# The first six query units of a transformer layer in another order: three head pairs per token half

## What was changed

The first six query units become head pairs 0, 1 and 2 on the first 512 tokens, then the same pairs on the next 512 (before: pairs 0 and 1, twice). The first three weights stay in their places until both of their units are done. Tile 4 is turned behind unit 1, tiles 5 to 7 behind unit 2; from tile 8 on the tiles begin two units later, and one of them moves behind unit 16. GpSimd asks for weight 0 when x tile 2 has landed (before: tile 0), for weight 1 when tile 3 has landed (as before, its wait was on tile 3), and for weight 2 right after weight 1 (before: when tile 7 had landed). SyncE asks for the first rotation table before tile 4, and for tile 4 when weight 1 has landed (before: weight 0). ScalarE and VectorE get new lists for the beginning.

```diff
@@ -48,15 +48,16 @@
 def stage_order():
 
     seq = [("ln", i) for i in range(4)]
-    q = [(0, 0), (1, 0), (0, 1), (1, 1)] + [(p, t) for p in range(2, 8) for t in range(2)]
+    q = [(p, t) for t in range(2) for p in range(3)] + [(p, t) for p in range(3, 8) for t in range(2)]
     k = [(p, 4 * half + t) for half in range(2) for p in range(8) for t in range(4)]
-    nxt = 4
+    nxt = 8
     for u, (p, t) in enumerate(q + k):
         seq.append(("u", u, p, t))
-        if u < 2:
-            seq += [("ln", i) for i in ((4,), (5, 6, 7))[u]]
-            nxt = (5, 8)[u]
-        elif u >= 3 and u % 2 and nxt < 32 and (u < 16 or u >= 17):
+        if u == 1:
+            seq.append(("ln", 4))
+        elif u == 2:
+            seq += [("ln", 5), ("ln", 6), ("ln", 7)]
+        elif u >= 5 and (u % 2 or u == 16) and nxt < 32:
             seq.append(("ln", nxt))
             nxt += 1
     assert nxt == 32
@@ -149,8 +150,8 @@
 
 def weight_slot(u):
 
-    if u < 4:
-        return u % 2
+    if u < 6:
+        return u % 3
     if u < 16:
         return u // 2
     return 8 + (u - 16) // 4
@@ -158,8 +159,8 @@
 
 def weight_last(n):
 
-    if n < 2:
-        return 3 + n
+    if n < 3:
+        return 4 + n
     if n < 8:
         return 2 * n + 2
     return 16 + 4 * (n - 7)
@@ -390,13 +391,13 @@
     def _(sp):
         for i in range(8):
             if i == 4:
-                sp.wait_ge(w_in[0], 32)
+                sp.dma_start(out=csb[:, 0:1024], in_=csd[0]).then_inc(cs_in[0], 16)
+                sp.wait_ge(w_in[1], 32)
             sp.dma_start(out=xtile(i), in_=xt[i * 128:(i + 1) * 128, :]).then_inc(xpre_in[i], 16)
             if i == 0:
                 sp.dma_start(out=ident_b[:], in_=idb).then_inc(id_in, 16)
                 sp.dma_start(out=blkmask[:], in_=blk).then_inc(id_in, 16)
-        for t in range(2):
-            sp.dma_start(out=csb[:, t * 1024:(t + 1) * 1024], in_=csd[t]).then_inc(cs_in[t], 16)
+        sp.dma_start(out=csb[:, 1024:2048], in_=csd[1]).then_inc(cs_in[1], 16)
         for i in (8, 9):
             sp.dma_start(out=xtile(i), in_=xt[i * 128:(i + 1) * 128, :]).then_inc(xring_in[i % 2], 16)
 
@@ -524,8 +525,8 @@
 
         for n in range(24):
             s = n % 3
-            if n < 3:
-                gp.wait_ge(xpre_in[(0, 3, 7)[n]], 16)
+            if n < 2:
+                gp.wait_ge(xpre_in[2 + n], 16)
             if n >= 3:
                 gp.wait_ge(u_proj, weight_last(n - 3))
             src = wq[n] if n < 8 else wk[n % 8]
@@ -839,19 +840,20 @@
         rstd(3)
         turned(2)
         turned(3)
+        unit(0)
         rstd(4)
+        unit(1)
+        turned(4)
         rstd(5)
-        unit(0)
-        turned(4)
         rstd(6)
-        unit(1)
         turned(5)
         rstd(7)
         turned(6)
         turned(7)
+        unit(2)
         rstd(8)
         rstd(9)
-        for item in ORDER[10:]:
+        for item in ORDER[11:]:
             if item[0] == "ln":
                 turned(item[1])
                 if item[1] + 2 < 32:
@@ -982,20 +984,22 @@
         apply(3)
         stats(4)
         apply(4)
+        squares(0)
+        rotate(0, 0)
         stats(5)
         apply(5)
-        squares(0)
+        squares(1)
+        rotate(1, 0)
         stats(6)
         apply(6)
         stats(7)
         apply(7)
-        rotate(0, 0)
-        rotate(1, 0)
-        squares(1)
+        rotate(2, 0)
+        squares(2)
         stats(8)
         stats(9)
         apply(8)
-        for item in ORDER[10:]:
+        for item in ORDER[11:]:
             if item[0] == "ln":
                 i = item[1]
                 if i + 2 < 32:
```

## What the kernel has to compute

```python
xn = layernorm(x)                       # no gain, no offset
q, k, v = xn @ Wq.T, xn @ Wk.T, xn @ Wv.T
q, k = rope_interleaved(q), rope_interleaved(k)      # 16 heads, two halves of 64
o1, o2 = softmax(q1 @ k1.T / 8) @ v, softmax(q2 @ k2.T / 8) @ v
a = rmsnorm(o1 - lam * o2) * gamma * (1 - lambda_init)
h = silu((xn @ gate_w.T) * gate_s) * ((xn @ up_w.T) * up_s)
out = x + a @ Wo.T + (h @ down_w.T) * down_s
```

## Where the time went without the edit

| what | value |
|---|---|
| median of 3 runs | 3005.25 us |
| lowest and highest | 2929.49 and 3101.16 us |
| profiled execution, its time | 2929.48 us |
| profiled execution, span of the slowest core | 2927.9 us |
| TensorE busy | 2850.1 us, 97% of the span |
| ScalarE busy | 1570.8 us, 54% |
| VectorE busy | 871.3 us, 30% |
| share of TensorE in the chain that ended last | 93% |
| granted TensorE clock, mean of each core | 0.997 to 0.998 |

### Profiler output for the unedited kernel

One profiled execution on the slowest core, in us unless ns is written; L12 is line 12 of the kernel. 1 busy time (PEld: TensorE's weight loads), 2 busy tenths in 40 slices (PEclk: granted clock), 3 DMA queues, 4 the chain that ended last, 5 costly groups with the idle time before them and its releaser, 6 DMA issues.

```text
span 2927.9 us, 53128 instructions; the slowest of 8 cores (2920.2 to 2927.9 us)
## 1 busy us (share of the span) xinstructions
PE 2850.1 (97%) x20178; PEld 1449.2 (49%) x20552; DVE 871.3 (30%) x1496; ACT 1570.8 (54%) x1839; POOL 106.9 (4%) x209
## 2 busy tenths in 40 slices
PE   5999999999999999999999999999999999999999
PEld 2444444444444445555555555555555555555544
DVE  5555543320000003333333311223433333212121
ACT  3444443222111137777777756667777777766620
POOL 0000000000000000000000000000000000000000
PEclk9999999999999999999999999999999999999999
DMA  8764543341332122332432454552332333454467
GB/s 212 182 164 136 151 105 80 74 105 39 80 68 69 36 76 46 69 75 46 78 71 41 86 134 100 133 125 46 79 73 52 68 79 68 107 139 104 101 165 206
DMA packets 113775, 283.14 MB, mean 97 GB/s; under 512 B 11896, under 2 KB 52344, under 8 KB 107384
## 3 DMA queue, kind: packets, MB, share of 16 engines
q0 software_dynamic: 28800, 111.16, 22.5%
q1 hardware_dynamic: 84728, 168.55, 19.1%
HBM read 324.49 MB, written 66.32 MB: 133 GB/s over the span
## 4 chain that ended last, share of the span: by engine, by line
PE 93%; DMA 2%; issue 2%; DVE 1%; SPq 1%; ACT 0%; DVEq 0%; POOL 0%; ACTq 0%; POOLq 0%
PE ps_d L735 21%; PE ps_a L642 18%; PE ps_b L715 16%; PE ps_a L658 15%; PE ps_d L749 9%; PE ps_a L696 9%; PE ps_a L787 2%; PE ps_b L787 1%; DMA part<-pout 1%; PE ps_b L609 1%; DMA xpre<-xt 1%; DMA wring<-wq 1%; SPq L464 0%; SPq L493 0%; DVE bnst L933 0%
## 5 line engine op out<-in xcount | busy, mean ns | idle before, releaser
L902 ACT ACTIVATE eb<-ps_a,bias_sb 128x1024 bf16<-128x1024 f32 x1024 | 1084.2, 1110 | 446.4 <-PE ps_a L698 446.2
L735 PE MATMUL ps_d<-xn_all,wgu 128*128 128x512 bf16 x2641 | 627.6, 379 | 16.1 <-DVE ast L1081 6.0
L715 PEld LDWEIGHTS ps_b<-vt,eb 128*128 128x128 bf16 x8192 | 469.5, 98 | 197.8 <-issue 190.2
L642 PE MATMUL ps_a<-xn_all,wring 128*128 128x512 bf16 x2496 | 560.7, 381 | 6.8 <-ACT xn_all L815 3.5
L715 PE MATMUL ps_b<-vt,eb 128*128 128x129 bf16 x8192 | 553.7, 220 | 0.0
L658 PE MATMUL ps_a<-wvb,xn_all 128*128 128x512 bf16 x2007 | 440.8, 379 | 3.6 <-ACT kraw L826 1.4
L735 PEld LDWEIGHTS ps_d<-xn_all,wgu 128*128 128x128 bf16 x2816 | 259.4, 98 | 265.2 <-issue 14.5
L642 PEld LDWEIGHTS ps_a<-xn_all,wring 128*128 128x128 bf16 x2560 | 246.1, 98 | 289.8 <-issue 8.9
L658 PEld LDWEIGHTS ps_a<-wvb,xn_all 128*128 128x128 bf16 x2048 | 200.0, 98 | 241.8 <-issue 1.5
L749 PE MATMUL ps_d<-h_bf,wdn 128*128 128x512 bf16 x1303 | 310.2, 380 | 9.4 <-DVE pout L1071 3.2
L696 PE MATMUL ps_a<-qt,kt 64*128 64x512 bf16 x1024 | 308.7, 381 | 3.5 <-ACT eb L902 1.7
(11 more groups left out here) (107 smaller groups left out, 1390.6 us busy)
## 6 DMA issues: line engine op xcount, KB each, us to landing
wgu<-gu POOLq DMA_DIRECT2D x88, 512.0 KB, 8.2
xring<-xt SPq DMA_DIRECT2D x24, 1024.0 KB, 5.8
wdn<-dn POOLq DMA_DIRECT2D x32, 704.0 KB, 8.7
wring<-wk POOLq DMA_DIRECT2D x32, 512.0 KB, 8.4
k_s<-kst SPq DMA_DIRECT2D x64, 256.0 KB, 2.2
kt<-k_s SPq DMA_DIRECT2D x64, 256.0 KB, 5.2
v_s<-vst SPq DMA_DIRECT2D x32, 512.0 KB, 2.9
vt<-v_s SPq DMA_DIRECT2D x16, 1024.0 KB, 12.4
```

Of the source, the lines that this page charges most:

```text
L642: mm = pe.matmul(dst, wring[:, ws + eo * 2048 + k * 128:ws + eo * 2048 + (k + 1) * 128], xn_all[:, x0:x0 + 512], start=(k == 0), stop=(k = ...
L715: mm = pe.matmul(ps_o[:, c0:c0 + 129], eb[:, e0:e0 + 128], vt[:, b * VS:b * VS + 129], start=(b == 0 and a % 3 == 0), stop=(b == 31 and a ...
L735: mm = pe.matmul(bank, wgu[:, w0 + k * 128:w0 + (k + 1) * 128], xn_all[:, k * 1024 + t * 512:k * 1024 + (t + 1) * 512], start=(k == 0), st ...
L902: ac.activation(eb[:, e0:e0 + 1024], ps_s[:, bb * 1024:(bb + 1) * 1024], AF.Exp, bias=bias_sb[:, h:h + 1], scale=0.125).then_inc(e_done, 1)
```

## Expected

TensorE, busy for 97% of the span, was taken to set the time. An earlier fourth unit (66 to 70, not 73.50), less 0.93 us for the lower clock, won net about 5 of 2929.48: 2925 us, range 2912 to 3030.

## Timing with the edit

About level: a run takes 0.32% more time than it did.

Measured side by side, the kernel before takes 2929.47 us and the changed one 2937.55 us (medians of 23 runs each); the ratio is 1.0032, 95% interval 1.0025 to 1.0039. The change makes the kernel about 9 us slower. (The median of 3005.25 us given first, like some runs here, held executions in which the cores of one die had a lower granted clock; the ratios leave those out.)

The account below looks back on a forecast made before the run.

Parts of the forecast that it names:

- The first unit starts 5 us earlier: Beginning: without the weight beside x tiles 0 to 3, unit 0 starts near 30 instead of 34.97, 5 us won.
- The fourth unit starts at 66 to 70 us: End of the beginning on TensorE: after waiting again for tile 7, the fourth unit starts at 66 to 70, not 73.50.
- the sum: The prediction's estimate of the beginning, from loads, VectorE's work and TensorE's waits: net about 5 us won.
- tile 4 landing near 42 us: Loads in the beginning: tile 4, asked for behind a second weight near 34, lands near 42 instead of 39.75.
- two rotations with squares: VectorE in the beginning: two rotations and squares, about 2.7 us each, go between the statistics of tiles 4 and 6.
- Everything behind the beginning runs as before: Behind the first 75 us or so: nothing changes; only the start of the first unit behind the gap moves the end.
- The strongest way to the slower side: Beginning: weights land after tile 3 is turned, tile 7 slips 10 us, TensorE idles longer: about 2936 us; no separate chance.
- The lower clock costs 0.93 us: Fourth unit on TensorE: it runs first at the lower clock, which gives back 0.93 us.

## Review

### Why the prediction was wrong

The prediction was 2925 us, about 5 us faster than the profiled execution; the kernel became about 9 us slower, by 0.32%. The stated range, 2912 to 3030, held the measured time, but its upper end came from the spread of the times before and not from the mechanism. **The main cause is the order of VectorE's instructions at two places.** In the beginning, the rotations of units 0 and 1 stand on the chain that leads to the turn of tile 7; further on, a tile that is ready to be applied stands behind the statistics of a tile whose load has not landed. With the two orders alone put right, and everything else as changed, ScalarE's copy of the result of unit 20 (a point behind which both kernels run alike; mean of the eight cores) came 7.46 us earlier, which makes up all but 0.3 us of the 7.75 us that it had lost.

Unit 20 was to end about 5 us earlier and ended 7.8 us later. Of these nearly 13 us, 7.2 lie before the end of unit 3 (2.2 us later, where 5 us were to be won), 0.8 between units 3 and 14, and 4.7 between units 14 and 20.

- *The first unit starts 5 us earlier.* Right. It began at 29.22 us instead of 33.88 us on the same core, and 4.2 us earlier in the mean of the cores; the first weight is now asked for behind the first three tiles, and the statistics of tile 3 began at 19.20 us instead of 24.56.
- *The fourth unit starts at 66 to 70 us.* Wrong, and the step that failed most: it started at 71.24 us on the slowest core. The 73.50 us that this was set against came from another core; on the same core it had been 70.83, and in the mean of the cores the start moved from 71.80 to 71.98 us, where 3.5 to 7.5 us were to be won. The parts were in the sum (tile 4 landing near 42 us, its statistics measured at 42.13; two rotations with squares, 2.7 us each in the sum and 2.4 measured), but they were not added along VectorE's list. In the kernel before, the stretch from the statistics of tile 4 to the end of the apply of tile 7 took 21.7 us without rotations (37.05 to 58.78 on core 1), 0.9 of them for the squares of unit 0. With two rotations and squares in place of these, 25.6 us were to be expected, and 25.6 were measured (42.13 to 67.69): with 3.6 us for the last turn and its copy this gives 71.3 us. The time that TensorE won with an earlier start was spent in waits of 2.84 us for VectorE's squares and of 5.71 and 3.30 us for the turned tiles 6 and 7. With the rotations moved behind tile 7 four units were done 4.80 us earlier, some 0.7 of it because tile 4 landed earlier in that execution. With tile 4 asked for one weight earlier it was 4.38 us; this delay was known to the sum through the 42 us.
- *Everything behind the beginning runs as before.* Wrong too. The new order of stages begins its tiles two units later and catches up by one tile behind unit 16, so that tiles 13 to 15 follow three consecutive units. Ahead of them stood a list that takes the statistics of tile 16 before it applies tile 15, and a ring of two places, in which tile 16 could be asked for only at 176.34 us. VectorE waited for it, tile 15 was applied 6.18 us after its turn in the list could have come, TensorE waited 3.52 us and went on at a granted clock of 0.79 in the next unit. Between the copies of units 14 and 20 this cost 4.7 us beyond the shifted tile (5.58 less 0.9); with the apply put ahead of the statistics hardly any of it was left, and the kernel took 2931.88 us instead of 2937.55.
- *The strongest way to the slower side* was to be a weight that lands late. That was not it for the first units: units 0 and 1 ran in one stretch on the slowest core. Tile 7 did come late, through VectorE's order and the later request of tile 4. A weight did come late further on: the fourth one, whose place is now held by the first weight for one unit longer, let TensorE wait at unit 6 on four of the eight cores, 0.58 us in the mean of all, and nothing in the sum stood for it.
- *The lower clock costs 0.93 us.* Too small: unit 3 took 8.38 us on the slowest core, 1.31 more than 7.07, and 9.11 us in the mean of the cores, 2.04 more. The 0.93 had been read from the third unit of the kernel before on one core, 8.00 us; in the mean of the cores that unit took 9.16 us. Such a price came a second time behind the stall at tile 15, which was not in the sum.

The Trainium skill states that VectorE and ScalarE take their instructions strictly in order (TensorE: Matmul & The Clock Gate, section "Architectural detail: the array is 16× 32×32, not 1× 128×128"). The trace agrees for VectorE: the apply of tile 15, with its own inputs there, stood 6.18 us behind the statistics of another tile, 3.22 of them while VectorE did nothing but wait for that tile's load.

Could the new order of pairs pay? With both orders of VectorE put right and tile 4 asked for earlier, the copy of unit 20 came 2.47 us ahead of the kernel before, and the ratio of the times was 0.9994 with an interval of 0.9982 to 1.0006: a gain in the trace of the beginning, none that the time could show.

### What to carry to other kernels

Work that is moved into the gap of one engine pays only if the engine that ends the gap is not given work along with it: add up that engine's own list, from the landing that starts it to the instruction that ends it, before counting the gain. A buffer that is kept for a second use delays the load that takes its place; look for the unit that waits for that load. When an order of stages is moved by a step, follow it to where it joins the old order again, and look there for instructions that wait for a load ahead of ones that are ready. In an engine's list, what is ready and awaited belongs ahead of what still waits for a load.

### What was not expected of the hardware

The cores do not finish alike behind the point where their work is the same. From the copy of unit 20 to the end of the span it took 2715.2 us on core 4 and 2723.2 us on core 1 of the changed kernel, and 2715.8 to 2720.8 us in the kernel before. As the time is that of the slowest core, a gain of a few us in the beginning need not arrive in it whole: with VectorE's rotations moved behind tile 7 the copy of unit 20 came 5.23 us earlier, but the time only 4.0 us (4.9 us over the kernel before, against 8.9 in the changed kernel; medians of the executions in the ratios). What makes the cores differ there was not tested.
